# Latent attention with a binarized linear layer: 128 keys for the first query tile, and low halves, one-column operations and bias sums moved in the start-up

**Profiler page.** How to read it: one execution, slowest core, us unless ns; L and a number is a source line. 1 busy time by engine, 2 the same in 40 slices (tenths; PEclk the granted TensorE clock), 3 DMA queues, 4 the chain that set the end, 5 groups by cost and what they waited for, 6 DMA issues and landing times.

```text
span 1437.9 us, 27602 instructions
## 1 busy us (share of the span) xinstructions
PE 1396.2 (97%) x9786; PEld 1267.2 (88%) x9786; DVE 1154.9 (80%) x2756; ACT 1200.2 (83%) x2555; POOL 990.6 (69%) x573
## 2 busy tenths in 40 slices
PE   6889999999999999999999999999999999999997
PEld 4679999997899999998898999999889999999987
DVE  5868888886788888887677889887677888888887
ACT  4468888996788988898688888999778988888886
POOL 6776777777567777768765777777765777667750
PEclk9999999999999999999999999999999999999999
DMA  9751212212333222221333222221233322221100
GB/s 266 218 132 49 73 50 63 63 49 63 75 101 84 77 63 64 63 51 29 77 95 94 66 68 63 63 63 49 63 74 89 88 56 64 63 63 49 41 20 31
DMA packets 46958, 106.83 MB, mean 74 GB/s; under 512 B 9333, under 2 KB 17830, under 8 KB 46822
## 3 DMA queue, kind: packets, MB, share of 16 engines
q1 hardware_dynamic: 43360, 94.01, 25.7%
q0 software_dynamic: 3296, 11.01, 2.6%
q10 hardware_dynamic: 166, 0.03, 0.0%
HBM read 48.92 MB, written 9.96 MB: 41 GB/s over the span
## 4 chain that ended last, share of the span: by engine, by line
PE 84%; ACT 6%; DVE 4%; POOL 3%; DMA 2%; issue 1%; SPq 1%; DVEq 0%; POOLq 0%; ACTq 0%
PE turn L1494 16%; PE ring L1439 11%; PE ring L1471 8%; PE u_ps L1512 8%; PE ring L1469 8%; PE ring L1470 8%; PE u_ps L1513 8%; PE o_ps L1532 4%; PE o_ps L1533 4%; PE ring L1452 2%; ACT probs L755 2%; PE ring L1384 1%; PE ring L1378 1%; POOL k_rope L347 1%; DVE probs L1028 1%; ACT probs_hi L764 1%
## 5 line engine op out<-in xcount | busy, mean ns | idle before, releaser
L1028 DVE TENSOR_SCALAR_CACHE_REDUCE probs<-ring,c_t 128x1024 f32<-128x1024 f32 (+7 forms) x512 | 413.4, 809 | 103.6 <-PE ring L1471 99.8
L1038 DVE TENSOR_TENSOR probs_lo<-turn,probs_hi 128x512 fp32r<-128x512 f32 (+1 forms) x640 | 400.8, 630 | 68.8 <-ACT probs_hi L764 63.8
L764 ACT ACTIVATE probs_hi<-turn 128x512 fp32r<-128x512 f32 (+1 forms) x640 | 350.3, 549 | 112.1 <-PE turn L1494 106.1
L755 ACT ACTIVATE probs<-probs,row_min 128x1024 f32<-128x1024 f32 (+7 forms) x512 | 394.3, 771 | 11.8 <-DVE probs L1028 9.2
L1494 PE MATMUL turn<-ident,probs 128*128 128x128 f32 x2304 | 385.7, 275 | 6.0 <-ACT probs L755 3.7
L1494 PEld LDWEIGHTS turn<-ident,probs 128*128 128x128 f32 x2304 | 285.7, 140 | 31.7 <-ACT probs L755 9.2
L1512 PE MATMUL u_ps<-probs_hi,kv_nat 128*128 128x256 f32 x1152 | 313.2, 301 | 0.0
L1513 PE MATMUL u_ps<-probs_lo,kv_nat 128*128 128x256 f32 x1152 | 288.8, 280 | 0.0
L1469 PE MATMUL ring<-k_hi,q_hi 128*128 128x512 f32 (+2 forms) x768 | 279.9, 364 | 0.0
L1471 PE MATMUL ring<-k_hi,q_lo 128*128 128x512 f32 (+2 forms) x768 | 263.6, 343 | 0.0
L1470 PE MATMUL ring<-k_lo,q_hi 128*128 128x512 f32 (+2 forms) x768 | 262.9, 342 | 0.0
(11 more groups left out here) (218 smaller groups left out, 2566.8 us busy)
## 6 DMA issues: line engine op xcount, KB each, us to landing
swapped<-k_rope SPq DMA_DIRECT2D x128, 128.0 KB, 2.3
wv<-wv_scratch SPq DMA_DIRECT2D x62, 256.0 KB, 4.1
wp<-wp_scratch SPq DMA_DIRECT2D x62, 192.0 KB, 3.5
wp<-wp_scratch SPq DMA_DIRECT2D x31, 256.0 KB, 3.1
swapped<-q_y SPq DMA_DIRECT2D x62, 128.0 KB, 2.3
swapped<-q_x SPq DMA_DIRECT2D x62, 128.0 KB, 2.3
k_hi<-qb_kv_hi SPq DMA_DIRECT2D x16, 256.0 KB, 3.7
k_lo<-qb_kv_lo SPq DMA_DIRECT2D x16, 256.0 KB, 4.6
```

The lines of the kernel that those rows point to most:

```text
L755: act.activation(p, p, ACT.Exp, scale=-1.0, bias=row_min[:, r:r + 1], accum_out=row_sum[:, g % 4, w, h:h + 1]).then_inc(exp_ready, 1)
L764: act.activation(probs_hi[:, r % 4, 0:width], turn[r % 2][:, 0:width], ACT.Identity).then_inc(turned_hi, 1)
L1028: dve.tensor_scalar(probs_of(g, w, h), ring[slot_of(entry)][:, KEY_COLUMN[qt]:KEY_COLUMN[qt] + keys], c_t[b % 2][:, qt, ds(pair * 2 + h, 1 ...
L1038: dve.tensor_tensor(probs_lo[:, r % 4, 0:width], turn[r % 2][:, 0:width], probs_hi[:, r % 4, 0:width].bitcast(F32), ALU.subtract).then_inc ...
```

**Starting point.**

- time, median of three: 1443.93 us
- the profiled execution's own time: 1439.73 us
- its span: 1437.9 us
- TensorE matmul busy: 1396.2 us (97%)
- TensorE weight load busy: 1267.2 us (88%)
- VectorE busy: 1154.9 us (80%)
- ScalarE busy: 1200.2 us (83%)
- GpSimd busy: 990.6 us (69%)
- chain that ended last: PE 84%, ACT 6%, DVE 4%, POOL 3%
- granted TensorE clock, mean: 0.996

**Computes.**

```python
xn = layernorm(x)
kv_c = xn @ W_kvd + b_kvd                      # 64 columns
q_c = xn @ W_qd + b_qd                         # 192 columns
keys = concat(heads(kv_c @ W_ku + b_ku), rope(heads(kv_c @ W_kr + b_kr)))
queries = concat(heads(q_c @ W_qu + b_qu), rope(heads(q_c @ W_qr + b_qr)))
scores = einsum('bhqd,bhkd->bhqk', queries, keys) / sqrt(192)
probs = softmax(where(causal, -1e9, scores))
ctx = einsum('bhqk,bhkd->bhqd', probs, heads(kv_c @ W_vu + b_vu))
attn = ctx @ W_o + b_o
bw = where(w >= 0, 1, -1) * mean(abs(w), axis=1) - w + w
out = x + attn + xn @ bw.T + bias
```

**Modification.** The score product of query tile 0 is 128 keys wide and no longer 256; all other tiles keep their chunks. The three one-column results of each fold are computed by ScalarE in folded_high, ahead of the high halves, and no longer by VectorE in folded_low. The low halves of heads 8 and 9 stand after the first and the second rotary operation of VectorE. The low halves of heads 8 and 9 thus come ahead of bias_leave, and no longer behind it. The bias sums on TensorE stand after folds 8 and 9 and the turn of head 11.

```diff
-KEY_CHUNKS = {qt: [(c, max(256, min(HALF, (qt + 1) * P - c))) for c in range(0, (qt + 1) * P, HALF)] for qt in range(NT)}
+KEY_CHUNKS = {qt: [(c, min(HALF, (qt + 1) * P - c)) for c in range(0, (qt + 1) * P, HALF)] for qt in range(NT)}
 KEY_CHUNKS[4] = [(0, 384), (384, 256)]
@@ folded_high (ScalarE)
                 act.wait_ge(fold_full, i + 1)
+                if i == 0:
+                    act.wait_ge(ident_made, 8)
+                    act.wait_ge(bprod_ready, 1)
                 if p >= 3 and h == 0:
                     wait_stored(act, p - 2)
                 f, (parts, values) = fold_ps[i % 2], parts_of(p)
                 folded = f[:, 0:130].rearrange("p (b c) -> p b c", b=2)[:, :, 0:64]
-                act.activation(wq_part(parts, 0)[:, h, :, 64 * h:64 * h + 64], folded, ACT.Identity, scale=-SCALE)
+                to = slice(64 * h, 64 * h + 64)
+                act.activation(bias_p[to, p:p + 1, QUERY_X + h], f[to, 130:131], ACT.Identity, scale=-SCALE)
+                act.activation(wc_a[:, i:i + 1], f[:, 64:65], ACT.Identity, scale=SCALE)
+                act.activation(nat_wc[0:64, KVC + i:KVC + i + 1], f[0:64, 129:130], ACT.Identity, scale=SCALE)
+                act.activation(wq_part(parts, 0)[:, h, :, to], folded, ACT.Identity, scale=-SCALE)
@@ folded_low (VectorE)
-                dve.tensor_tensor(values[64:P, 1, h, :], f[64:P, 256:512], values[64:P, 0, h, :].bitcast(F32), ALU.subtract)
-                dve.tensor_scalar(bias_p[to, p:p + 1, QUERY_X + h], f[to, 130:131], -SCALE, None, ALU.mult)
-                dve.tensor_scalar(wc_a[:, i:i + 1], chunks[:, 0, 64:65], SCALE, None, ALU.mult)
-                dve.tensor_scalar(nat_wc[0:64, KVC + i:KVC + i + 1], chunks[0:64, 1, 64:65], SCALE, None, ALU.mult).then_inc(fold_lo, 1)
+                dve.tensor_tensor(values[64:P, 1, h, :], f[64:P, 256:512], values[64:P, 0, h, :].bitcast(F32), ALU.subtract).then_inc(fold_lo, 1)
@@ VectorE's order
             folded_low(7)
-            rope(dve, 0, range(0, 3))
+            rope(dve, 0, range(0, 1))
+            folded_low(8)
+            rope(dve, 0, range(1, 2))
+            folded_low(9)
+            rope(dve, 0, range(2, 3))
             bias_leave()
-            rope(dve, 0, range(3, 4))
-            folded_low(8)
-            folded_low(9)
-            rope(dve, 0, range(4, 5))
+            rope(dve, 0, range(3, 5))
             rope(dve, 0, range(5, 6))
@@ TensorE's order
             turn_head(10)
-            biases()
             fold(8)
             fold(9)
             turn_head(11)
+            biases()
             turn_head(12)
```

**Estimate beforehand.** Past the start-up TensorE was taken as the limit, busy 97% of the span. Narrow products at +17 us and the start-up at -2 us gave 1443.9 + 17 - 2 = 1459 us, range 1434 to 1464 us.

**Effect.** New time over old: 0.9955, so close to no change.

The changed kernel took 1436.59 us (1435.24 to 1438.01, four runs) where the kernel before took 1443.93 us: a ratio of 0.9955, 95% interval 0.9942 to 0.9967, so 4.8 to 8.4 us less. A second comparison, with 12 runs of the changed kernel, gave 0.9978 (0.9967 to 0.9989). The kernel is faster; how much of the first difference belongs to the change is part of what follows.

The account below looks back on a forecast made before the run.

Parts of the forecast that it names:

- the pace of a narrow product: First query tile's 192 score products: 128 columns likelier than not near plain f32's 1.68 ns a column, +18 us, about 17 reaching the end.
- its own two rows: Plain f32 products of the folds: 65 columns take 0.22 us and 256 columns 0.54 us, so 1.68 ns a column.
- The way to the other side: First query tile: 128-column products keep the wide pace, 0.06 to 0.09 us each, saving 6 to 11 us; about 1434 us.
- The start-up was forecast to give 2 us: Start-up to about 80 us: earlier low half of head 8 against slower one-column operations, net -2 us.
- Two readings of the start-up: Folds: head 8's low half stands two rotary operations earlier; one-column operations on ScalarE add some 0.3 us a fold.
- the price named against the gain: 16 folds: three one-column operations go from VectorE (0.15 us) to ScalarE (0.25 us), some 0.3 us a fold more where on the path.

**Why the prediction was wrong.**

It forecast 1459 us, 15 us slower than the 1443.9 us of the kernel before. The kernel took 1436.6 us, 7.3 us faster, and in a second, larger comparison 1438.6 us beside 1442.5 us.

The step that failed is the pace of a narrow product. The prediction took it as likelier than not that a 128-column score product on the rounded type runs near the pace of the plain f32 products, 1.68 ns a column, and made 18 us more of 192 products. The profile shows 0.06 us from the first narrow product to the next, 0.47 ns a column, the same as 256 columns in 0.12 us; with 64 keys, which leaves out the other scores of the tile, it is 0.03 us. No slower pace appears at 128 or at 64 columns. Different types had been compared: the plain f32 product has two records for each matmul where the rounded one has one, which alone was a reason not to carry its pace over. The estimate did not follow from its own two rows either: 0.22 us for 65 columns and 0.54 us for 256 give 0.33 us for 128 columns, and the 0.21 us came from the slope alone.

The way to the other side that the prediction gave, a product at the same pace and 6 to 11 us saved, had the right pace for the first product of a tile and too large a size. Each product has a weight load of its own, and these loads start 0.11 to 0.12 us apart whether the products are 256, 128 or 64 columns wide. So only the first of a tile's three narrow products takes 0.06 us; the next two take 0.11 us each at 128 and at 64 columns. Three products went from 0.36 to 0.285 us. Another 0.02 us is given back at the turns (transposes) behind them: from the first product to the second turn it is 0.47 us with 256 keys and 0.42 us with 128 and with 64. An undisturbed step, with two such tiles, became 0.07 to 0.08 us shorter, so 64 tiles save some 2.4 us. That the loads are what holds the products, and not another cost of each product, is argued from these spacings.

The loads agree with the Trainium skill, "TensorE: Matmul & The Clock Gate", section "LDWEIGHTS (loading the stationary operand)": a load takes about its number of columns divided by 1.2 in nanoseconds, whatever the rows. For 128 columns that gives an estimate of 107 ns. The traces have 0.11 to 0.12 us between the starts of the loads of one tile, at 128 and at 64 moving columns.

The narrow width is the main cause of the faster time: alone, with the start-up of before, it took 1440.44 us beside 1442.51 us (ratio 0.9983, 0.9972 to 0.9993). The profiles place only part of this: from the second to the last step they are 0.4 to 0.9 us shorter with 128 keys, as steps with waits gave some back.

The start-up was forecast to give 2 us. In the first profile of the change it did: the fold of head 10 started 4.3 us earlier, TensorE was 6.0 us ahead at the fold of head 12, and 2.0 us were left at the first score product and 1.6 us at the second step. The rest went into waits of 4.37 and 1.42 us of ScalarE for stores of earlier parts. GpSimd issues the last of those stores at 76.3 us where it had done so at 75.7 us: seven of its operations took 1.30 to 1.51 us beside those of VectorE, where in the kernel before two had taken over 1.2 us. Some of the 4.3 us is scatter, as a kernel with the start-up of before reached that fold at 55.4 us in one profile and at 56.9 us in another.

As a gain of the timed kernel it isn't shown: the start-up's changes with the 256-key tile took 1442.82 us beside 1442.51 us (ratio 1.0005, 0.9997 to 1.0013). Two readings of the start-up were off. The low half of head 8 stands three rotary operations earlier, and not two, and also ahead of bias_leave, by which VectorE takes the bias sums out of PSUM. And the price named against the gain, 0.3 us a fold more in the round trip for the one-column operations on ScalarE, left out that the three on VectorE stood in the same round trip: they took 0.3 to 0.4 us ahead of the signal, and the three on ScalarE take 0.2 to 0.3 us. With these operations alone moved, TensorE came to the last projection ahead of the first score product at 77.1 us where it had come at 78.6. That kernel still took 1448.52 us (ratio 1.0034). Its profile has a VectorE subtraction of 6.70 us in place of 1.61 us, alongside a series of GpSimd additions, and TensorE idle for 5.3 us behind it. Later it has two stretches at the lower clock, worth some 3 us together. How the two share the loss isn't shown.

The first difference of 7.3 us between medians is more than the parts give. With narrow width and start-up apart, medians fell by 2.1 us and rose by 0.3 us; the whole, timed again beside 17 runs of the kernel before, was 3.9 us below it by the medians and 3.2 us by the ratio, and 2.1 us below it among runs with a mean granted clock of 0.993 or 0.994. The four runs of the first comparison were all at 0.997. So some of the 7.3 us was likely the clock. This is argued, as the clocks of the kernel before in the first comparison aren't on record. What stays open is whether the whole change also makes the high clock more frequent: its runs had a mean clock of 0.9938, those of the kernel before beside them 0.9918, and the start-up's changes alone 0.9928 beside 0.9927.

**What to carry to other kernels.**

Price a narrower matmul from rows of the same type and from the weight loads beside it, and not from another type: 128 columns brought 0.02 us a product where half of 0.12 us could be hoped for, with the loads still 0.11 us apart. Before an order is changed in a start-up, follow which other engine's chain ends next; a lead of 6 us on TensorE became 1.6 to 2.0 us here, since GpSimd's chain of parts and stores had not moved. And when a change is worth 0.2%, look at the granted clock of every run, and compare runs at the same clock before a difference is put down to the code. Do it with care, as a change can itself alter how often the clock falls.

**What the runs showed of the hardware that was not expected.**

VectorE and GpSimd can hold each other up for much longer than an instruction. In one profile a VectorE subtraction with two inputs in SBUF started 0.11 us before eight GpSimd additions, by the records. It took 6.70 us, and ended 1.1 us after the last of them, about its own time of 1.2 us. Where it started 0.41 us before them, it took 1.61 us and the additions 6.62 us in place of 5.6 us. In the profile of the whole change single GpSimd operations of 0.31 and 0.45 us took 1.30 and 1.45 us beside such VectorE operations. The Trainium skill, "SBUF — State Buffer", section "SBUF: two separate sides", says that GpSimd and certain VectorE operations (among them those with two SBUF inputs, against a GpSimd operation that reads SBUF) share a port pair under an exclusive lock, and that who comes second fully blocks for the other's whole instruction. The traces agree on the blocking, and in this one case it lasted for a series of eight instructions and fell on the engine whose record started first. The starts of GpSimd's records are rough, so which engine truly came first isn't shown.

Much of the scatter between executions goes with TensorE's clock. The kernel before ranged from 1439.28 to 1447.29 us in 31 runs; its three runs with a mean clock of 0.996 took 1440.2 us on average, and its run at 0.988 took 1447.3 us. The stretches at 1.2 GHz lay at 55 to 62 and 96 to 99 us in the profile of before, at 68 to 71 and 95 to 98 us in that of after, and at 38 to 48 and 96 to 103 us with the start-up's changes alone. The fall at 96 us in the profile of before came in a wait of TensorE of 2.9 us, and that at 95 us in the profile of after in one of 3.1 us. With the one-column operations alone the clock also fell at 419 and 764 us, after waits of 0.94 us; the kernel before had a wait of 0.93 us in the same place as the first and kept 2.4 GHz.
